# Turning the gathered token rows of an expert stage with a DMA instead of TensorE

**Profile.** The page is one execution under the profiler, slowest core; times in us unless marked ns, Lnnn a source line. Parts: engine busy times, 40 slices in busy tenths (PEclk is TensorE's granted clock), DMA queues, the critical chain, the costliest instruction groups (busy, mean ns, idle before and its releaser), DMA issues. The chain is left out here.

```text
span 1426.0 us, 30118 instructions
## 1 busy us (share of the span) xinstructions
PE 1313.9 (92%) x10714; PEld 914.2 (64%) x10715; DVE 746.9 (52%) x1679; ACT 519.4 (36%) x1033; POOL 438.9 (31%) x391
## 2 busy tenths in 40 slices
PE   1599999999999986999999899999999979999998
PEld 1467776677766763777777555555555547777775
DVE  4478878787787866863333333333333313333323
ACT  3444444444444434332223244444444421111111
POOL 0333444334433331035430112122122132444433
PEclk9699999999999997999999999999999989999999
DMA  5224423344333443544432433333433341454333
GB/s 170 93 71 139 161 109 107 129 148 150 107 113 131 165 138 133 168 116 105 89 89 89 84 103 112 118 111 110 118 110 111 118 163 40 177 181 149 132 134 119
DMA packets 94526, 174.94 MB, mean 123 GB/s; under 512 B 21505, under 2 KB 27777, under 8 KB 94465
## 3 DMA queue, kind: packets, MB, share of 16 engines
q1 hardware_dynamic: 79008, 136.49, 28.4%
q0 software_dynamic: 13248, 36.78, 9.4%
q10 hardware_dynamic: 2208, 0.82, 0.2%
HBM read 117.28 MB, written 56.77 MB: 122 GB/s over the span
## 5 line engine op out<-in xcount | busy, mean ns | idle before, releaser
L1270 PE MATMUL gu<-xT,WG 128*128 128x256 f16 x3072 | 350.9, 275 | 21.8 <-DVE WD L1557 11.4
L1270 PEld LDWEIGHTS gu<-xT,WG 128*128 128x128 f16 x3072 | 303.0, 99 | 73.4 <-DVE WD L1557 12.1
L1281 PE MATMUL rgu<-WG,xh 128*128 x876 | 213.6, 380 | 5.4 <-issue 5.4
L1696 DVE SCALAR_TENSOR_TENSOR actv<-gu,up_inv,sg 128x512 f32<-128x512 f32 x64 | 48.0, 751 | 252.6 <-ACT sg L1533 252.4
L1251 POOL DMA_INDIRECT xg<-xn_dram,idx x76 | 71.9, 945 | 344.6 <-DVE idx L1246 324.2
L1533 ACT ACTIVATE sg<-gu,gate_inv 128x512 f32<-128x512 f32 x64 | 43.9, 687 | 318.0 <-PE gu L1270 318.0
L1288 PE MATMUL yp<-WD,ah 128*128 128x512 f16 x512 | 152.3, 379 | 1.2 <-DVE al L1701 1.2
L1281 PEld LDWEIGHTS rgu<-WG,xh 128*128 128x128 f16 x876 | 85.6, 98 | 95.0 <-issue 10.8
L655 PE MATMUL ring<-hh,qkvT 128*128 128x256 f16 x512 | 116.3, 275 | 6.0 <-DVE hl L973 6.0
L655 PE MATMUL ring<-hl,qkvT 128*128 128x256 f16 x512 | 116.2, 275 | 0.0
L1948 DVE TENSOR_TENSOR alr<-rat,ahr 128x256 f16<-128x256 f32 x72 | 30.6, 425 | 160.6 <-ACT ahr L1914 160.6
(11 more groups left out here) (240 smaller groups left out, 2246.3 us busy)
## 6 DMA issues: line engine op xcount, KB each, us to landing
y_dram<-ysb SPq DMA_DIRECT2D x72, 256.0 KB, 3.1
xl<-in_L_attn_x SPq DMA_DIRECT2D x16, 512.0 KB, 4.4
xn_dram<-xn SPq DMA_DIRECT2D x16, 512.0 KB, 6.4
wraw<-in_L_ffn_w_gate_up SPq DMA_DIRECT2D x16, 512.0 KB, 6.7
xT_dram<-x SPq DMA_DIRECT2D x16, 512.0 KB, 2.8
xr<-in_L_attn_x SPq DMA_DIRECT2D x16, 512.0 KB, 5.7
x_dram<-x SPq DMA_DIRECT2D x32, 256.0 KB, 2.1
xT<-xT_dram SPq DMA_DIRECT2D x16, 512.0 KB, 6.6
```

The costliest lines, as they stand in the source:

```text
L1270: ins = pe.matmul(gu[:, h, f * tokens:(f + 1) * tokens], w[:, kk, b, a0:a0 + P], x[:, kk, a], start=(kk == 0 and (a, b) == PASSES[0]), sto ...
L1281: ins = pe.matmul(gu[bank][:], x(kk, a), w[:, 0, kk, b, :], start=(i == 0), stop=(i == len(done) - 1))
L1696: v.scalar_tensor_tensor(out=actv[:, g % 2], in0=gu[g % 2][:, 1].rearrange("p (f t) -> p f t", f=FT), scalar=up_inv[:, 1:2], in1=sg[:], op ...
```

**Starting point.**

| | us |
|---|---|
| time, median of 3 runs (lowest to highest) | 1428.18 (1427.99 to 1429.99) |
| the profiled execution | 1427.74 |
| its span in the profile | 1426.0 |
| TensorE busy in the span | 1313.9 (92%) |
| VectorE, ScalarE, GpSimd busy | 746.9, 519.4, 438.9 |

**Computes.**

```python
xn = _layernorm(x)
probs = softmax(xn @ w_gate)                       # 8 experts
topk_w, topk_ids = top_k(probs, 2)                 # weights divided by their sum
gu = einsum('th,ehf->etf', xn, w_gate_up)          # 512 -> 2 * 256 per expert
act = silu(gate) * up
eo = einsum('eti,eih->eth', act, w_down)           # 256 -> 512
routed = einsum('te,eth->th', combine, eo)
shared = _silu_and_mul(xn @ w_sh_gate_up) @ w_sh_down
x = x + attention(xn) + routed + shared
```

**Change tried.** The rows are split before they are turned. ScalarE copies `xg` to f16 (`xsp[..., 0, :]`), GpSimd subtracts to get the rest (`xsp[..., 1, :]`), and a transposing DMA from the SyncE queue turns both halves at once from SBUF to SBUF, 128 x 1024 f16 into one of four buffers `xh`. The scale of x is applied earlier, where `xn` is made, instead of in the split. The split works three tiles ahead. `xh` and `ysb` lie in the `raw` buffer, which is free in this stage.

```diff
-AHEAD = 4
+AHEAD = 6
...
-                act.activation(sd[:, par], ve[:, par], ACT.Sqrt).then_inc(S["sd_ready"], 1)
+                act.activation(sd[:, par], ve[:, par], ACT.Sqrt, scale=X_SCALE ** -2).then_inc(S["sd_ready"], 1)
...
-                xh = sb(c, "xh", [P, 2, 2, KT, P], F16)
+                xsp = sb(c, "xsp", [P, 2, 2, DIM], F16)
+                XH = 4
+                xh = raw[:, 1].rearrange("p i c -> p (i c)").bitcast(F16)[:, 0:XH * 2 * DIM].rearrange(
+                    "p (s k t) -> p s k t", s=XH, t=P)
...
-                ysb = sb(c, "ysb", [P, 2, DIM])
+                ysb = raw[:, 0, 0:2]
...
                 @block.sync
...
+                    def turn(r, i):
+
+                        if not (isinstance(r, int) and r < XH):
+                            wait_apart(sp, S["gu_full"], r - XH + 1, S["sp_passed"])
+                        wait_apart(sp, S["low_ready"], r + 1, S["sp_passed"])
+                        sp.dma_start_transpose(xh[:, i % XH], xsp[:, i % 2].rearrange("p a c -> p (a c)")
+                                               ).then_inc(turned[i % 2], 16)
...
+                    with sp.Fori(1, SLOT_TILES // XH) as h:
+                        for i in range(XH):
+                            turn(XH * h + i + 3, i + 3)
+                            store(XH * h + i, i % 2)
...
                 @block.gpsimd
...
+                    def low_part(q, par):
+                        r = 2 * q + par
+                        pool.wait_ge(S["high_ready"], r + 1)
+                        pool.tensor_tensor(xsp[:, par, 1], xg[:, par], xsp[:, par, 0], ALU.subtract
+                                           ).then_inc(S["low_ready"], 1)
+                        pool.wait_ge(S["low_ready"], r + 1)
+                        gather(pool, *later(q, par, 2), S["pool_passed"])
...
                     def step(q, par, first):
-                        pool.wait_ge(S["xt_full"], 2 * q + par + 3)
-                        gather(pool, q + 2, par, S["pool_passed"])
+                        low_part(*later(q, par, 3))
...
                 @block.tensor
...
-                        pe.wait_ge(S["xl_ready"], r + 2)
+                        pe.wait_ge(turned[1 - par], 16 * (q + par + 1))
                         if not first:
                             pe.wait_ge(S["act_ready"], r)
-                        gate_up_rows(pe, gu, 1 - par, xs(1 - par), WG[:, nxt], FIRST)
+                        gate_up_rows(pe, gu, 1 - par, xs(i + 1), WG[:, nxt], FIRST)
                         pe.wait_ge(S["act_ready"], r + 1)
                         for f in range(FT):
                             ins = pe.transpose(at[par][:, f, :], actv[:, par, f * P:(f + 1) * P], ident[:])
                         ins.then_inc(S["at_full"], 1)
-                        turn(q + 1, par)
-                        gate_up_rows(pe, gu, 1 - par, xs(1 - par), WG[:, nxt], REST).then_inc(S["gu_full"], 1)
+                        gate_up_rows(pe, gu, 1 - par, xs(i + 1), WG[:, nxt], REST).then_inc(S["gu_full"], 1)
...
                 @block.scalar
...
+                    def high_part(q, par):
                         r = 2 * q + par
-                        act.wait_ge(S["xt_full"], r + 1)
-                        act.activation(xh[:, par, 0], xt[:], ACT.Copy, scale=X_SCALE).then_inc(S["xh_ready"], 1)
+                        act.wait_ge(xg_in[par], 16 * (q + 1))
+                        if not (isinstance(r, int) and r < 2):
+                            act.wait_ge(turned[par], 16 * q)
+                        act.activation(xsp[:, par, 0], xg[:, par], ACT.Copy).then_inc(S["high_ready"], 1)
...
                         act.activation(ah[:, par], at[par][:], ACT.Copy).then_inc(S["ah_ready"], 1)
-                        x_high(q + 1, par)
+                        high_part(*later(q, par, 3))
...
                 @block.vector
...
-                        x_low(q + 1, par)
                         v.wait_ge(S["act_ready"], r + 1)
                         weight(q + 1, par)
-                        v.wait_ge(xg_in[par], 16 * (q + 2))
-                        index(v, q + 2, par)
+                        next_index(*later(q, par, 5))
```

More of the change, by code:

```diff
@@ L156, in build @@
         attn = ExitStack()
+        ident16 = sb(attn, "ident16", [P, P], F16)
         qkvT = sb(attn, "qkvT", [P, KT, QKV], F16)
@@ L170, in build @@
         alpha = sb(attn, "alpha", [P, 2])
-        ident16 = sb(attn, "ident16", [P, P], F16)
         ounit = sb(attn, "ounit", [P, 1])
@@ L806, in take_xnT @@
                 bank = filled(act, f"xnT{i}", st)
-                act.activation(xnT[:, 2 * i:2 * i + 2, :], bank[:].rearrange("p (k t) -> p k t", k=2), ACT.Copy,
-                               scale=X_SCALE
+                act.activation(xnT[:, 2 * i:2 * i + 2, :], bank[:].rearrange("p (k t) -> p k t", k=2), ACT.Copy
                                ).then_inc(S["xnT_ready"], 1)
@@ L1791, in routed @@
                 yp = [c.enter_context(nc.psum_tensor(f"ryp{i}", [P, DIM], F32)) for i in range(2)]
-                xt = c.enter_context(nc.psum_tensor("xt", [P, KT, P], F32))
-                names = "gu_full act_ready sg_ready at_full ah_ready al_ready y_full y_ready xt_full xh_ready xl_ready cw_ready pool_passed"
+                names = ("gu_full act_ready sg_ready at_full ah_ready al_ready y_full y_ready high_ready low_ready "
+                         "cw_ready pool_passed sp_passed")
+                turned = [sem(c, f"turned{i}") for i in range(2)]
                 S = {x: sem(c, "r_" + x) for x in names.split()}
@@ L1796, in routed, with later @@
                 block = c.enter_context(nc.Block())
+                def later(q, par, tiles):
+                    return q + (par + tiles) // 2, (par + tiles) % 2
                 def run_steps(eng, step):
@@ L1809, in _, with store @@
                     load_tokens(sp, 1, 0, HALF)
-                    def step(q, par, first):
-                        r = 2 * q + par
+                    def turn(r, i):
[4 more added lines that the diff above has]
+                                               ).then_inc(turned[i % 2], 16)
+                    def store(r, par):
                         sp.wait_ge(S["y_ready"], r + 1)
@@ L1815, in step @@
                                      ).then_inc(y_out[par], 16)
-                    run_steps(sp, step)
+                    for r in range(3):
+                        turn(r, r)
+                    for r in range(XH):
+                        turn(r + 3, r + 3)
+                        store(r, r % 2)
+                    with sp.Fori(1, SLOT_TILES // XH) as h:
+                        for i in range(XH):
+                            turn(XH * h + i + 3, i + 3)
+                            store(XH * h + i, i % 2)
@@ L1818, in _ @@
                     for par in range(2):
                         sp.wait_ge(y_out[par], 16 * (SLOT_TILES // 2))
+                    sp.wait_ge(turned[0], 16 * (SLOT_TILES // 2 + 2))
+                    sp.wait_ge(turned[1], 16 * (SLOT_TILES // 2 + 1))
                 @block.gpsimd
                 def _(pool):
-                    for par in range(2):
-                        pool.wait_ge(S["xt_full"], par + 1)
-                        gather(pool, 1, par, S["pool_passed"])
+                    def low_part(q, par):
[5 more added lines that the diff above has]
+                        gather(pool, *later(q, par, 2), S["pool_passed"])
@@ L1827, in step @@
+                    for r in range(3):
+                        low_part(r // 2, r % 2)
                     def step(q, par, first):
-                        pool.wait_ge(S["xt_full"], 2 * q + par + 3)
-                        gather(pool, q + 2, par, S["pool_passed"])
+                        low_part(*later(q, par, 3))
                     run_steps(pool, step)
-                    for par in range(2):
-                        pool.wait_ge(xg_in[par], 16 * (SLOT_TILES // 2 + 2))
+                    pool.wait_ge(xg_in[0], 16 * (SLOT_TILES // 2 + 3))
@@ L1835, in _ @@
+                    pool.wait_ge(xg_in[1], 16 * (SLOT_TILES // 2 + 2))
                 @block.tensor
                 def _(pe):
[L1837 to L1842, removed]
@@ L1844, in xs @@
-                    def xs(par):
-                        return lambda kk, a: xh[:, par, a, kk, :]
+                    def xs(i):
+                        return lambda kk, a: xh[:, i % XH, a * KT + kk, :]
                     def place(r):
@@ L1849, in place, with tile @@
                         return bass.ds(e, 1)
-                    turn(0, 0)
-                    turn(0, 1)
-                    pe.wait_ge(S["xl_ready"], 1)
+                    pe.wait_ge(turned[0], 16)
                     gate_up_rows(pe, gu, 0, xs(0), WG[:, place(0)], range(3 * KT)).then_inc(S["gu_full"], 1)
-                    def tile(q, par, first, places):
+                    def tile(q, i, first, places):
+                        par = i % 2
```

(25 more changed lines are left out.)

**Effect.** Run time went down by 1.4%.

| | before | after |
|---|---|---|
| time, median (lowest to highest), us | 1428.09 (1427.68 to 1429.99) | 1408.40 (1407.51 to 1409.15) |
| the profiled execution, us | 1427.74 | 1409.07 |
| its span, us | 1426.0 | 1407.3 |

The ratio after to before is 0.9861, with a 95% interval of 0.9849 to 0.9874: 1.4% faster, clear of noise. The groups by line in 1030 to 1130 us of the kernel after answer to the earlier trace rows; the columns are count, busy us, mean ns, and the idle time before.

A forecast was written before the change was run, and what follows sets the result against it. The prediction took TensorE's row as the path that sets the routed stage's end: 1428 - 31 (transposes removed) + 5 (longer start) = 1402 us, stated as 1403 us, range 1395 to 1455 us.

The forecast's parts named there:

- a row of work that TensorE never leaves: Routed stage: TensorE works all the time, 22 tiles of 4.55 us in 100 us, and its row sets the stage's end.
- 72 times 0.43: Routed stage, TensorE: dropping four transposes of x per tile frees 0.43 us in each of 72 tiles, 31 us.
- The room of the DMA: Routed stage: the transposing DMA of 256 KB has some 4.3 us from issue to landing and fits at 3 to 4 us.
- The rival: Routed stage: the transposing DMA takes 6 us or more, its loop sets tiles of 4.95 us, about 1462 us; slower 0.37.
- GpSimd, ScalarE, VectorE: Routed stage: ScalarE's copy stays about as long, VectorE loses one operation, GpSimd gains a subtraction of about 1.1 us.
- al still came in time: Routed stage, before the down matmuls: al is done at 1064.75 and wanted at about 1065.0 with 0.43 us less between.
- The start: Routed stage's start: subtraction and first transposing DMA add about 5 us before the first matmul.

**Why the prediction was right, and which terms it had wrong.**

The prediction said 1403 us, in a range of 1395 to 1455 us, and most likely faster. The kernel took 1408.4 us, 19.7 us or 1.4% less than before.

**The cause of the gain: TensorE time that was removed.** From the stage's first transposes of the activation to its last matmul TensorE needs 27.3 us less (332.6 us before, 305.3 us after). The prediction took four transposes of x per tile at 0.43 us from a row of work that TensorE never leaves. That is what happened. With four useless transposes per tile put back into the changed kernel, everything else as changed, it took 1432.9 us, and its eight tiles 37.22 us, as before the change (37.19 us). With the transposes left out of the kernel before, and nothing done in their place, eight tiles took 34.17 us, as in the changed kernel.

**The number of tiles that gain was mis-sized: 72 times 0.43 was 31 us, and 27.3 us came.** TensorE's loop holds eight tiles. Eight times in the stage, where it enters or repeats the loop (a jump), the next matmul starts a nearly fixed time after al (the low part of the activation) is ready, whatever TensorE had left to do: 2.85 to 2.93 us at the seven repeats, 2.59 to 2.65 us at the entry. About half of it isn't the branch but two reads of expert numbers that stand at the loop's head: of 2.88 us they take some 1.5 us, counter and branch 0.5 us. In that tile the removed 0.43 us turned into waiting: 0.70 us at a jump before, 1.17 us after, 9.1 us for 5.4 us over the eight, 3.7 us in all. The transposes left out of the kernel before gave the same 1.17 us with no transposing DMA there, and the loop unrolled to 24 tiles gave 6.9 us back for six jumps less, 5.7 us of them between the stage's first transposes of the activation and its last matmul. Whether the wait shrinks if the two reads are made earlier was not tried. The prediction had the 0.70 us of "issue" in its row and did not ask whether a tile that ends in a wait would give back what it saves.

**The room of the DMA: right, and with some luck.** The prediction put 4.3 us at the disposal of the transposing DMA, from its issue to its use two tiles later, and guessed 3 to 4 us for it, from the plain store's 3.1 us. It landed in 3.1 us. Issued at 1061.82 it had landed at about 1064.9, and was wanted at 1066.1 at the earliest; TensorE never waited for it inside the loop. No row had priced the DMA: it took about twice the engines' time of a store (190 GB/s for 385 GB/s, their share in the stage 0.78 for 0.37), and that cost nothing only because they had it free. With the loop unrolled to 24 tiles single turns landed in 4.5 to 4.7 us, and TensorE waited for three of them. The rival was a loop over two tiles, from the transposes of the activation to the split's halves (2.5 us), through the DMA (T) and six matmuls (1.4 us), so (2.5 + 1.4 + T) / 2 per tile; it overtakes the old tile at T of about 5 us and costs 1462 us at 6 us. It did not come about, but its mechanism is real. With every transposing DMA issued twice T was 5.8 us (3.1 us for the first, 4.5 us for the second, 1.29 us behind it; whether its place in the queue or the load on the engines delays the second isn't shown), the tile 4.97 us, and the kernel took 1463.2 us, with TensorE waiting for the turned rows.

**GpSimd, ScalarE, VectorE: as said.** ScalarE's copy takes 0.62 us for 0.60 us before, the subtraction 1.16 us for the estimated 1.1 us, and al still came in time with 0.43 us less work ahead of its use.

**The start: right in sum, by luck in part.** About 5 us was given for the subtraction and the first DMA, and it was 5.4 us. The first gate-and-up matmul came 10.9 us after the last matmul of the stage ahead, where it came 7.1 us after it before: 3.8 us more. The other 1.6 us is TensorE's clock, which the prediction did not have. After the 10.9 us without work the granted clock was 0.50, the lower of its two levels (1.2 of 2.4 GHz), until 828.05 us, 5.3 us after the first matmul; the 18 matmuls took 6.64 us. In the kernel before, where transposes ran from 3.5 us after the last matmul on, the clock was 0.50 too, but only until 1.9 us after the first matmul, and the 18 took 5.00 us. Part of this is scatter: with the useless transposes put back and with 24 tiles per pass, after the same 10.9 to 11.0 us without work, the 18 took 5.87 and 5.81 us. The windows of the kernel after show it (PE and PEld busy, then DVE, ACT, POOL, then the granted clock, the DMA share and GB/s):

```profile
820.00:824.00 4.00, 1.21 (x3) 0.51 (x4) 0.15 (x1) 0.63 (x1) 1.80 (x3) 0.50 0.98 230
824.00:828.00 4.00, 4.00 (x11) 1.48 (x10) 0.00 (x0) 0.00 (x0) 1.31 (x2) 0.50 0.52 111
828.00:832.00 4.00, 4.00 (x21) 1.86 (x20) 1.50 (x5) 1.85 (x4) 1.15 (x1) 0.99 0.06 26
```

and of the kernel before:

```profile
817.00:821.00 4.00, 4.00 (x16) 1.62 (x15) 0.69 (x1) 0.60 (x1) 0.94 (x1) 0.70 0.60 209
821.00:825.00 4.00, 4.00 (x23) 2.08 (x22) 1.78 (x5) 1.93 (x4) 0.00 (x0) 1.00 0.02 8
```

From 816 to 820 us the DMA engines are busy for 0.98 of the time: the first turn, issued at 817.17, shares them with 1 MB of tokens loaded for the next stage, issued at 815.19 and 815.58, and landed in 4.3 us instead of 3.1 us. Another 1.2 us behind its landing goes to the read of the first tile's expert number, which TensorE's sequencer begins only then. Whether a later load would help was not tried.

**Not foreseen: 1.6 us at the end of the stage.** The wait until the next stage's first matmul was 12.0 us for 10.4 us; it was 11.2 us with the useless transposes put back and 10.6 us in the kernel before without its transposes. What holds it was not tried. A further 1.6 us in the profiled pair is scatter of the stage ahead.

The sum is then 27.3 - 5.4 - 1.6 - 1.6 = 18.7 us between the spans, for the 26 us that the prediction had; 3.7 us of the difference are the jumps, 1.6 us the end of the stage and 1.6 us scatter. The time came 5.4 us above the 1403 us that was said.

**What to carry to other kernels.**

Work that an engine on the critical path drops is worth its distance in the timeline, times the tiles in which that engine never waits; a tile that ends in a wait counted from another engine (here a loop's jump, 2.9 us after al) gives nothing back, so count those tiles first, and look at what the sequencer does there (here two register reads, 1.5 us). Moving a transposition to a DMA pays if its landing fits into the tiles by which the split runs ahead: write down issue, landing and use, and ask how busy the DMA engines will be: with a second turn of the same size right behind each, landing in 4.5 us where the first took 3.1 us, a gain of 20 us became a loss of 35 us. A longer idle of TensorE ahead of a stage can be paid for a second time: here the granted clock stayed at 0.50 for 3.0 to 5.3 us of the first matmuls, for 1.9 us before.

**What the runs showed of the hardware.**

- A transposing DMA of 256 KB from SBUF to SBUF lands in 3.1 us, as a plain store of 256 KB to DRAM did, but it goes in 1024 packets of 256 B (25164 packets under 512 B for some 24 tiles, 674 before) and moves some 190 GB/s of the engines' time (an estimate from the added traffic), against 385 GB/s for the stores. The Trainium skill, "Advanced Engine Details and Errata", section X-Bar Transpose (TRN2), has transposing DMAs as fast as regular ones and expects 350 to 400 GB/s. The trace agrees for the landing of one, and not for the time that it takes from the engines.
- A transposing DMA occupies the SyncE queue for 1.24 us, a plain store of the same size for 0.37 us.
- A read of a number from SBUF into a register of TensorE's sequencer takes 0.31 us, 0.7 us with what is computed from it, and a compare-and-branch 0.21 us; matmuls behind them in the program wait for both.
- Four transposes of 128x128 f32 hold TensorE for 0.43 us, though the row gives each a mean of 273 ns: pipelined instructions are priced by the distance between starts.
